# Low-rank feed-forward gated for all batches at once; routed feed-forward with its bias added by VectorE

### What is the reference?

```python
def _L1_ffn_ref(x, W_org, lora_down, lora_up, lora_keys, Wq):   # the low-rank one: E, R, K = 8, 64, 128
    base = jnp.einsum('bsi,oi->bso', x, W_org)
    q = jnp.einsum('bi,ki->bk', x.mean(axis=1), Wq)
    scores = jnp.einsum('bk,ek->be', q, lora_keys) / math.sqrt(K)
    coeffs = jax.nn.softmax(scores, axis=-1)
    h = jnp.einsum('bsi,eir->bser', x, lora_down)
    delta = jnp.einsum('be,bser,ero->bso', coeffs, h, lora_up)
    return base + delta * (SCALE * MULTIPLIER)

def _L2_ffn_ref(x, W_base, b_base, W_router, A, B):              # the routed one: 8 experts of rank 16, top 2
    logits = x_flat @ W_router.T
    probs = jax.nn.softmax(logits, axis=-1)
    topk_probs, topk_idx = jax.lax.top_k(probs, TOP_K)
    topk_probs = topk_probs / jnp.sum(topk_probs, axis=-1, keepdims=True)
    combine = jnp.einsum('nk,nke->ne', topk_probs, onehot)
    h = jnp.einsum('nd,erd->ner', x_flat, A)
    expert_out = jnp.einsum('ner,eor->no', h * combine[:, :, None], B) * SCALING
    return x_flat @ W_base.T + b_base + expert_out
...
x = x + jnp.tanh(g_ffn[1]) * _L1_ffn_ref(_layernorm(x, axis=-1), ...)
x = x + jnp.tanh(g_ffn[2]) * _L2_ffn_ref(_layernorm(x, axis=-1), ...)
```

### What does the change do?

In the low-rank stage the loops over pairs become straight code. Products read h where the layernorm left it. The down product is made for four batches at once, 512 columns at a time, into four PSUM banks. The sum of h over rows, the query, the scores and the softmax are made for all eight batches at once, between down products of the first four batches; the query is no longer spread over 128 columns, but multiplied by the keys and summed over partitions by a product with ones. In the routed stage the product of ones with the bias is gone; the bias lies in all 128 partitions, VectorE multiplies it by the tanh gate once, and adds it to x of each batch before the update. The declarations of semaphores are cut.

```diff
@@ -1225,132 +1225,146 @@
 def l1_ffn(chip):
     nc = chip.nc
     layernorm_all(chip, "f1", transposed=True)
     h_t = chip.hall[:, :].rearrange("p (k t) -> p k t", k=KT)
     worg, down, up, wq, keys = l1_ffn_weights(chip)
+    HALF = NB // 2
     with ExitStack() as ctx:
         sb = lambda n, s, d=F32: chip.sb("f1_" + n, s, d, ctx)
         sem = lambda n: chip.sem("f1_" + n, ctx)
         ps = lambda n, s, d=F32: ctx.enter_context(nc.psum_tensor("f1_" + n, s, d))
-        psc, phl, pout = ps("ps_score", [P, 2, D]), ps("ps_hl", [P, 2, D]), ps("ps_out", [P, 2, D])
+        psc, phl, pout = ps("ps_score", [P, D]), ps("ps_hl", [P, KT, D]), ps("ps_out", [P, 2, D])
+        pq, pscore = psc[:, 0:NB], psc[:, NB:NB + NB * E1]
         ones = sb("ones", [P, P])
-        hs = sb("h_b", [P, 2, KT, P])
-        hm = sb("h_sum", [P, 2, KT])
-        qb = sb("q_bcast", [P, 2, P])
-        nmx = sb("neg_max", [P, 2, 1])
-        e8 = sb("exp", [P, 2, E1])
-        es = sb("exp_sum", [P, 2, 1])
-        er = sb("exp_rec", [P, 2, 1])
-        cc = sb("coeff", [P, 2, KT])
-        hl = sb("hl", [P, 2, KT, P])
+        hm = sb("h_sum", [P, KT, NB])
+        qk = sb("q_keys", [P, NB, E1])
+        mx = sb("max", [P, NB])
+        e8 = sb("exp", [P, NB, E1])
+        es = sb("exp_sum", [P, NB])
+        er = sb("exp_rec", [P, NB])
+        cc = sb("coeff", [P, NB, KT])
+        hl = sb("hl", [P, HALF, KT, P])
...
+        per_batch = lambda t, n: t[:, :].rearrange("p (b a) -> p b a", a=1).broadcast_to([t.shape[0], NB, n])
         with nc.Block() as block:
             @block.gpsimd
             def _(pool):
                 nc.gpsimd.memset(ones[:], 1.0).then_inc(s_c, 1)
-                with pool.Fori(0, NB // 2) as pair:
-                    for u in range(2):
-                        b = pair * 2 + u
-                        after(pool, s_y, b + 1)
-                        nc.gpsimd.tensor_copy(hs[:, u, :, :], h_t[:, :, bass.ds(b * P, P)]).then_inc(s_hs, 1)
             @block.tensor
             def _(pe):
                 pe.wait_ge(chip.s_l1f, 16 * 5)
-                pe.sem_inc(s_y, 2)
-                with pe.Fori(0, NB // 2) as pair:
-                    for u in range(2):
-                        b = pair * 2 + u
-                        after(pe, s_hs, b + 1)
-                        for t in range(KT):
-                            for k in range(KT):
-                                mm = nc.tensor.matmul(phl[:, u, t * P:(t + 1) * P], down[:, k, t * P:(t + 1) * P],
-                                                      hs[:, u, k, :], start=(k == 0), stop=(k == KT - 1))
+                pe.wait_ge(s_c, 1)
+                def downs(part, tiles):
+                    if part and tiles[0] == 0:
+                        pe.wait_ge(s_hl, HALF)
+                    for t in tiles:
+                        for k in range(KT):
+                            mm = nc.tensor.matmul(phl[:, t, :], down[:, k, t * P:(t + 1) * P],
+                                                  h_t[:, k, part * D:(part + 1) * D], start=(k == 0), stop=(k == KT - 1))
                         mm.then_inc(s_hp, 1)
-                        after(pe, s_hm, b + 1)
-                        for k in range(KT):
-                            mm = nc.tensor.matmul(psc[:, u, 0:1], wq[:, k, :], hm[:, u, k:k + 1],
-                                                  start=(k == 0), stop=(k == KT - 1))
-                        mm.then_inc(s_q, 1)
-                    for u in range(2):
-                        b = pair * 2 + u
-                        after(pe, s_qb, b + 1)
-                        nc.tensor.matmul(psc[:, u, 0:E1], qb[:, u, :], keys, start=True, stop=True).then_inc(s_sc, 1)
-                    for u in range(2):
-                        b = pair * 2 + u
-                        after(pe, s_x, b + 1)
-                        for k in range(KT):
-                            nc.tensor.matmul(pout[:, u, :], hs[:, u, k, :], worg[:, k, :], start=(k == 0), stop=False)
-                        after(pe, s_hl, b + 1)
-                        for t in range(KT):
-                            mm = nc.tensor.matmul(pout[:, u, :], hl[:, u, t, :], up[:, t, :], start=False,
-                                                  stop=(t == KT - 1))
-                        mm.then_inc(s_y, 1)
+                def queries():
+                    pe.wait_ge(s_hm, 1)
+                    for k in range(KT):
+                        mm = nc.tensor.matmul(pq, wq[:, k, :], hm[:, k, :], start=(k == 0), stop=(k == KT - 1))
+                    mm.then_inc(s_q, 1)
+                def scores():
+                    pe.wait_ge(s_qk, 1)
+                    nc.tensor.matmul(pscore, ones[:], qk[:, :, :].rearrange("p b e -> p (b e)"), start=True, stop=True)\
+                      .then_inc(s_sc, 1)
+                def outputs(b):
+                    if b >= 2:
+                        pe.wait_ge(s_x, b - 1)
+                    for k in range(KT):
+                        nc.tensor.matmul(pout[:, b % 2, :], h_t[:, k, b * P:(b + 1) * P], worg[:, k, :],
+                                         start=(k == 0), stop=False)
+                    pe.wait_ge(s_hl, b + 1)
+                    for t in range(KT):
+                        mm = nc.tensor.matmul(pout[:, b % 2, :], hl[:, b % HALF, t, :], up[:, t, :], start=False,
+                                              stop=(t == KT - 1))
+                    mm.then_inc(s_y, 1)
+                downs(0, (0, 1))
+                queries()
+                downs(0, (2,))
+                scores()
+                downs(0, (3,))
+                for b in range(HALF):
+                    outputs(b)
+                downs(1, range(KT))
+                for b in range(HALF, NB):
+                    outputs(b)
             @block.scalar
             def _(act):
-                with act.Fori(0, NB // 2) as pair:
-                    for u in range(2):
-                        b = pair * 2 + u
-                        after(act, s_nmx, b + 1)
-                        nc.scalar.activation(e8[:, u, :], psc[:, u, 0:E1], ACT.Exp, bias=nmx[:, u, :],
-                                             accum_out=es[:, u, :]).then_inc(s_e, 1)
+                act.wait_ge(s_sh, 1)
+                nc.scalar.activation(e8[:, :, :], e8[:, :, :], ACT.Exp).then_inc(s_e, 1)
             @block.vector
             def _(dve):
-                dve.sem_inc(s_x, 2)
-                dve.wait_ge(s_c, 1)
-                with dve.Fori(0, NB // 2) as pair:
-                    for u in range(2):
-                        b = pair * 2 + u
-                        after(dve, s_hs, b + 1)
-                        nc.vector.tensor_reduce(hm[:, u, :], hs[:, u, :, :], AX.X, ALU.add).then_inc(s_hm, 1)
-                    for u in range(2):
-                        b = pair * 2 + u
-                        after(dve, s_q, b + 1)
-                        nc.vector.tensor_scalar(qb[:, u, :], ones[:], psc[:, u, 0:1], 1.0 / P / float(P) ** 0.5,
-                                                ALU.mult, ALU.mult)\
-                          .then_inc(s_qb, 1)
-                    for u in range(2):
-                        b = pair * 2 + u
-                        after(dve, s_sc, b + 1)
-                        nc.vector.tensor_reduce(nmx[:, u, :], psc[:, u, 0:E1], AX.X, ALU.max, negate=True)\
-                          .then_inc(s_nmx, 1)
-                    for u in range(2):
-                        b = pair * 2 + u
-                        after(dve, s_e, b + 1)
-                        nc.vector.reciprocal(er[:, u, :], es[:, u, :]).then_inc(s_er, 1)
-                        after(dve, s_er, b + 1)
-                        for half in range(2):
-                            r = slice(64 * half, 64 * half + 64)
-                            nc.vector.tensor_scalar(cc[r, u, :], e8[r, u, :].rearrange("p (t h) -> p t h", h=2)[:, :, half],
-                                                    er[r, u, :], None, ALU.mult).then_inc(s_cc, 1)
-                        after(dve, s_cc, b * 2 + 2)
-                        after(dve, s_hp, b + 1)
-                        nc.vector.tensor_tensor(hl[:, u, :, :], phl[:, u, :].rearrange("p (t n) -> p t n", t=KT),
-                                                cc[:, u, :].rearrange("p (t a) -> p t a", a=1)
-                                                .broadcast_to([P, KT, P]), ALU.mult).then_inc(s_hl, 1)
-                    for u in range(2):
-                        b = pair * 2 + u
-                        after(dve, s_y, b + 3)
-                        nc.vector.scalar_tensor_tensor(out=chip.x_at(b), in0=pout[:, u, :], scalar=chip.tanh_g[:, 5:6],
-                                                       in1=chip.x_at(b), op0=ALU.mult, op1=ALU.add).then_inc(s_x, 1)
-                        row_stats(chip, dve, b, s_x, b + 3)
+                nc.vector.tensor_reduce(hm[:, :, :], h_t.rearrange("p k (b t) -> p k b t", b=NB), AX.X, ALU.add)\
```

(82 more changed lines are left out.)

### What does the profiler show before the change?

How to read it: one execution, slowest core, us unless ns; L and a number is a source line. 1 busy time by engine, 2 the same in 40 slices (tenths; PEclk the granted TensorE clock), 3 DMA queues, 4 the chain that set the end, 5 groups by cost and what they waited for, 6 DMA issues and landing times. The chain is left out here.

```text
span 1695.7 us, 26587 instructions
## 1 busy us (share of the span) xinstructions
PE 1434.3 (85%) x8867; PEld 887.1 (52%) x8875; DVE 1014.6 (60%) x1651; ACT 356.0 (21%) x705; POOL 69.9 (4%) x101
## 2 busy tenths in 40 slices
PE   0799957999999986798899999999687789996565
PEld 0566723444444435565677776667443656652232
DVE  2677657787783117333476676666534256767886
ACT  0333322111113003100211212211111223322221
POOL 4000001000000000000000000000004000000000
PEclk9899966999999997899999999999888799997887
DMA  5000000110100008100000000000220000000000
GB/s 207 1 1 0 1 23 33 38 38 19 37 14 1 0 15 182 71 0 0 18 27 22 26 26 20 26 20 18 79 35 1 1 1 1 0 0 1 12 19 19
DMA packets 52312, 44.56 MB, mean 26 GB/s; under 512 B 38498, under 2 KB 38690, under 8 KB 51363
## 3 DMA queue, kind: packets, MB, share of 16 engines
q1 hardware_dynamic: 52258, 43.85, 8.7%
HBM read 41.74 MB, written 2.10 MB: 26 GB/s over the span
## 5 line engine op out<-in xcount | busy, mean ns | idle before, releaser
L924 DVE TENSOR_SCALAR f_side<-f_chunk 128x1536 f16<-128x1536 f32 x165 | 148.2, 955 | 45.4 <-PE f_sum L768 44.1
L768 PE MATMUL f_sum<-f_side,f_diag 128*128 128x512 f16 x495 | 122.4, 390 | 8.1 <-DVE f_side L924 6.7
L768 PEld LDWEIGHTS f_sum<-f_side,f_diag 128*128 128x128 f16 x495 | 48.1, 100 | 90.4 <-issue 44.7
L1565 PE MATMUL a_ps_b<-h_all,weights_a 128*128 (+1 forms) x768 | 90.5, 276 | 1.2 <-PEq L124 1.2
L1565 PEld LDWEIGHTS a_ps_b<-h_all,weights_a 128*128 128x128 f32 x768 | 87.5, 192 | 5.9 <-issue 5.9
L1653 PE MATMUL a_ps_y<-weights_a,a_o_t 128*128 128x512 f32 x192 | 87.0, 599 | 2.8 <-DVE a_v_ones L1785 2.0
L787 PE MATMUL f_gate<-h_all,f_w_t 128*128 128x512 f32 (+1 forms) x176 | 86.7, 593 | 0.0
L787 PE MATMUL f_up<-h_all,f_w_t 128*128 128x512 f32 (+1 forms) x176 | 79.6, 592 | 0.0
L839 PE MATMUL f_sum<-weights_a 128*128 128x512 f32 (+1 forms) x176 | 75.7, 592 | 0.0
L446 PE MATMUL a_o<-weights_a 128*128 128x128 f32 x512 | 71.3, 291 | 0.0
L382 PE MATMUL a_proj<-h_all,a_wqk 128*128 (+1 forms) x64 | 36.0, 675 | 40.8 <-PEq L375 39.5
(11 more groups left out here) (334 smaller groups left out, 2664.8 us busy)
## 6 DMA issues: line engine op xcount, KB each, us to landing
f_chunk<-in_l_w SPq DMA_DIRECT2D x30, 256.0 KB, 3.1
weights_a<-in_l_wgu SPq DMA_DIRECT2D x16, 232.0 KB
weights_a<-in_l_wq SPq DMA_DIRECT2D x48, 64.0 KB, 2.4
weights_a<-in_l_wo SPq DMA_DIRECT2D x1, 3072.0 KB, 11.8
weights_a<-in_l_wd SPq DMA_DIRECT2D x16, 192.0 KB, 3.1
x_res<-in_x SPq DMA_DIRECT2D x1, 2048.0 KB, 8.2
ctx_nat<-in_ctx SPq DMA_DIRECT2D x1, 2048.0 KB, 13.5
ctx_tr<-in_ctx_tr SPq DMA_DIRECT2D x4, 512.0 KB, 13.6
```

What stands on the lines that cost most here:

```text
L768: mm = nc.tensor.matmul(psum[:, j, :], diag[:, k, :], side[:, k % RING, j * D:(j + 1) * D], start=(k == 0), stop=(k == LEVELS - 1), skip_g ...
L924: nc.vector.tensor_scalar(side[:, k % RING, :], wch[:, u, :], bounds[k], steps[k][0], ALU.is_le if k < ZERO else ALU.is_gt, ALU.mult).then ...
L1565: mm = nc.tensor.matmul(pb[:, u % 2, g * P:(g + 1) * P], wq_of(k, u, g), h_t[:, k, bass.ds(b * P, P)], start=(k == 0), stop=(k == KT - 1))
```

### What were the times without the change?

| | us |
|---|---|
| time, median of three | 1702.91 |
| the profiled execution: time | 1697.46 |
| the profiled execution: span | 1695.7 |
| TensorE busy, whole span | 1434.3 (85%) |
| VectorE busy, whole span | 1014.6 (60%) |
| low-rank stage after its layernorm: first copy of h starts, last statistics of x start | 700.60, 798.91 |
| window 725.2 to 749.8 (second pair): TensorE busy, VectorE busy, granted clock | 24.24, 7.42, 1.00 |
| window 749.8 to 774.3 (third pair): TensorE busy, VectorE busy, granted clock | 24.14, 7.42, 1.00 |
| routed stage after its layernorm: first and last copy of h start, last update of x starts | 1235.1, 1283.5, 1298.4 |
| window 1235.0 to 1299.2: TensorE busy, VectorE busy, GpSimd busy, granted clock | 57.78, 26.29, 19.27, 0.95 |
| largest idle time put down to TensorE's sequencer in one group (projections of the first attention) | 39.5 |

### What did the forecast say?

Both changed stages were taken as bound by TensorE. Savings of 12 us in the low-rank stage and 6.5 us in the routed stage sum to 18.5 us; 1702.9 - 18.5 gives 1684.5 us, range 1679 to 1692.

### Faster or slower?

Change in run time: -0.71%.

Over 20 runs each, the changed kernel takes 1691.91 us (median; 1679.0 to 1701.39) and the kernel before 1704.02 us (1700.75 to 1711.42): a ratio of 0.9929, 95% interval 0.9913 to 0.9945, or 12.1 us less. The profiled execution took 1690.47 us, with a span of 1688.5 us against 1695.7 us before, so the two traces differ by 7.2 us only.

A forecast was written before the change was run, and what follows sets the result against it.

The forecast's parts named there:

- Both stages are bound by TensorE, so its own time counts: Low-rank and routed stages: TensorE's own time counts; VectorE's small operations cost nothing except 1.5 us of TensorE waits.
- fewer and wider passes: Low-rank stage: down product 3.1 us less, query 5.8, scores 3.3; 12 us counted as groups overlap a little.
- the softmax chain: Low-rank stage: the gating chain fits under the other two down tiles, after two (6.9 us) fill the sum over h.
- The bias product is 6.9 us at 0.43 us a pass: Routed stage: the bias product, 9.0 us over 16 passes in the profile, counts 6.9 us at 0.43 each.
- The router's chain: Routed stage: without the bias product, VectorE's router chain still ends before TensorE needs it, though narrowly.
- laying out queries: End of routed stage: GpSimd lays out queries for 14.4 us after its last copy and may take back 0.5 us.
- Straight code might starve TensorE's sequencer: Strongest way to a slower kernel: TensorE's sequencer waits for instructions; 39.5 us idle would give 1724 us; slower 0.02.

### Why was the prediction right in its sum and too high in the measured gain?

The forecast was 1684.5 us (1679 to 1692), from a sum of 18.5 us saved; measured were 1691.91 us and 12.1 us saved. The range held it by 0.1 us, and that is luck: what took 6 us off the gain stood nowhere in the forecast.

**The main cause of the measured outcome.** TensorE's own work in the two stages shrinks, and this is worth 18.4 us when its clock stays up in the attention between them: with five unread products placed in pauses of the third layer's attention, the kernel before took 1697.45 us and the changed one 1679.08 us. Without such products, the fastest executions on record are 1696.48 and 1679.0 us, 17.5 us apart, which says nearly the same.

Left unfilled, those pauses let the clock fall from 2.4 to 1.2 GHz in many executions. In the two profiles the unchanged attention takes 419.5 and 427.9 us, at a granted clock in its last batch of 1.00 and 0.70. Filling the pauses takes 6.3 us (3.8 to 9.0) off the kernel before and 12.6 us, give or take 5, off the changed one; the difference, 6.3 us, is as large as the gain that did not arrive. That falls in these pauses cost time is shown. That they are all of the 12.6 us is not: in the traces of the changed kernel without and with the products the attention differs by 8.3 us (427.9 and 419.6), the whole span by 12.2, and 2.0 of the other 3.9 us arise before the low-rank stage starts. The Trainium skill, "TensorE: Matmul & The Clock Gate", section "A second HAM failure mode: psum-queue depth-cycling", tells of a bfloat16 kernel in which short idle times between groups of matmuls let the clock swing between its two levels; the float32 traces here agree, with a fall right after a pause of 1.42 us.

**"Both stages are bound by TensorE, so its own time counts": right.** The low-rank stage went from 113.1 to 100.1 us in the kernels with filled pauses, 13.0 us less, where 12 were forecast from fewer and wider passes. The down product's passes, the query (7.6 to 1.0 us busy) and the scores (2.9 to 0.3 us, and no more wait) account for most of it, and the softmax chain hid under the down product: after its layernorm TensorE waited for nothing in the stage but 1.4 us at its start, where it had waited 2.2 us.

**"The bias product is 6.9 us at 0.43 us a pass": undersized.** The base products of two batches in a row start 6.37 us apart in the filled kernel before

```profile
1268.30 3.60 PE L1958 MATMUL f_ps_out<-f_w_base,f_h_b 128*128 128x512 f32 x8
1271.82 1.12 PE L1959 MATMUL f_ps_out<-f_bias,f_ones 1*128 1x512 f32 x2
...
1274.67 3.60 PE L1958 MATMUL f_ps_out<-f_w_base,f_h_b 128*128 128x512 f32 x8
```

and 5.17 us apart in the filled changed kernel,

```profile
1252.98 3.60 PE L1972 MATMUL f_ps_out<-f_w_base,f_h_b 128*128 128x512 f32 x8
...
1258.15 3.60 PE L1972 MATMUL f_ps_out<-f_w_base,f_h_b 128*128 128x512 f32 x8
```

so the product cost 1.20 us a batch and not 0.86. From first router product to last update the stage went from 61.3 to 51.8 us in these two kernels, 9.5 us less. The router's chain did keep ahead of TensorE, as forecast: the only wait inside the loop, for ScalarE's copy, is 4.3 us before and after.

**Two costs of the same change were missed or too small.** From the last update of the third attention to the first router product, the kernel before takes 17.9 us and the changed one 21.2 us (filled kernels), and in all nine traces it is 17.9 to 19.1 us with the bias loaded as one row and 20.0 to 21.4 us with it loaded into 128 partitions. SyncE issues that load in the layernorm's block, and the block ends only when the last issue is done; one load's issue behind the bias grew, in the kernel before

```profile
1221.11 0.29 SPq L129 DMA_DIRECT2D f_bias<-in_l_bias  x1
...
1222.49 7.34 SPq L129 DMA_DIRECT2D weights_a<-in_l_wv  x1
```

and in the changed kernel

```profile
1217.80 0.43 SPq L129 DMA_DIRECT2D f_bias<-in_l_bias  x1
...
1219.43 9.70 SPq L129 DMA_DIRECT2D weights_a<-in_l_wv  x1
```

That the load is the reason was read from traces and not tried by itself. Where the stage was changed alone, its start was slower too (20.0 us). At the end of the stage GpSimd, laying out queries, became the last engine: VectorE waited 2.1 us at the next layernorm where it had waited 0.8 us, 1.3 us lost where 0.5 were forecast. So 13.0 + 9.5 - 3.3 - 1.3 = 17.9 us, close to the 18.4 measured. That the forecast of 18.5 came as close is in part luck: a stage start slowed by 3.3 us was not in it, and a bias product undersized by 2.6 us and a low-rank stage undersized by 1.0 us made up for that.

**The step that failed** was the last one, taking the sum off the median before as if the rest of the kernel kept its time. The forecast priced nothing for it; the attention between the two stages, with the same code, took 8.4 us more in the profile after, and 6.3 us of the 18.4 did not arrive. The profile before was an execution at 1697.46 us, and its runs' median 1702.91 us: the 5.5 us between them were a sign that the unchanged part varies. That run had caught no fall in the third attention, and it was a rare one: of 66 other executions of the kernel before only five took less than 1700 us.

**"Straight code might starve TensorE's sequencer": did not happen.** TensorE waited 1.4 us in the whole low-rank stage, none of it for its sequencer.

**What stays open** is why the changed kernel loses more than the kernel before, and whether all of it is lost in this attention: the slowest of its executions took 1701.39 us, 22 us over the filled kernel, and none of these was profiled. A kernel with the old low-rank stage and only the routed one changed also showed both falls in its trace, so they need no change at all. Moving the attention by 2.6 us of unread work made the changed kernel, if anything, faster (a ratio to before of 0.9908 against 0.9929), which hints that the moment at which the pauses come matters, but the intervals overlap. The difference between the two kernels' losses, 6.3 us, is itself uncertain by about 5.6 us.

### What carries over to other kernels?

Where TensorE is busy, wider passes (512 columns in place of 128) and fewer small products pay as their passes add up. A gain in one stage is only seen at the end if the others keep their clock: look at the granted clock of the unchanged stages in both traces before explaining a lost gain by the change, and where TensorE pauses for one or two us between short groups, unread products in the pause can be cheaper than the pause (6.3 us off the kernel before, for five products). A wide spread of times went with such falls here: 22 us over the changed kernel's 20 runs unfilled and 3.7 us over 5 filled, 15 us over the kernel before's 29 unfilled and 9 us over 12 filled. One profile shows one execution: compare its time and mean clock with those of the other runs before it is called typical.

### What did the runs show of the hardware?

- TensorE's clock fell from 2.4 to 1.2 GHz in a pause of 2.46 us and right after one of 1.42 us in some executions and not in others, with the same instructions. Of the nine traces seven left a pause unfilled at one site or both, and six of them show a fall.
- A product over one partition (ones times bias, 512 columns, two passes) cost 1.20 us of TensorE's time in a batch, by what the batch took with and without it. Two passes of 512 columns over 128 partitions took 0.86 us.
- VectorE's added addition of two SBUF tensors and GpSimd's copy of h could slow each other where they met. The tile views give 610/614/615 ns (least, median, greatest) for the copy before and 611/686/1072 after, and 681/684/1099 ns for the addition. Two places in the timeline of the changed kernel, each with a pair of additions: in the first the copy was slowed most, in the second one of the additions, so that the pair took 1.70 us in place of 1.28.

```profile
1244.27 1.28 DVE L2025 TENSOR_TENSOR x_res<-x_res,f_bias 128x512 f32 x2
1244.96 1.07 POOL L1943 COPY f_h_b<-h_all 128x512 f32 x1 [9.38 <-PE f_ps_out L1967]
...
1257.17 1.70 DVE L2025 TENSOR_TENSOR x_res<-x_res,f_bias 128x512 f32 x2
1257.47 0.85 POOL L1943 COPY f_h_b<-h_all 128x512 f32 x1 [6.74 <-PE f_ps_out L1967]
```

  The Trainium skill, "GPSIMD Engine Reference", section "8. Key points", says that GpSimd shares its SBUF interfaces with VectorE and contends with VectorE instructions that have two SBUF inputs; these rows agree. It cost nothing on the path here: inside the loop TensorE waited for neither.
